# Attention maxima of a head: one bank, then the other two banks in one reduction

**Trace summary.** How to read it: one execution, slowest core, us unless ns; L and a number is a source line. 1 busy time by engine, 2 the same in 40 slices (tenths; PEclk the granted TensorE clock), 3 DMA queues, 4 the chain that set the end, 5 groups by cost and what they waited for, 6 DMA issues and landing times.

```text
span 627.4 us, 7512 instructions
## 1 busy us (share of the span) xinstructions
PE 431.4 (69%) x2157; PEld 271.2 (43%) x2157; DVE 427.7 (68%) x1050; ACT 264.9 (42%) x536; POOL 321.3 (51%) x313
## 2 busy tenths in 40 slices
PE   1999999904877877879787877789988885030000
PEld 1556657702424434434343433568777764030000
DVE  8999993184745656655589894477778788960294
ACT  0977771014356676765836355423212110020122
POOL 2677777478777777720000000007777777837312
PEclk9999996555557889786957666555555555555555
DMA  7200000000000000010000000020011111131002
GB/s 250 60 1 1 0 0 3 13 1 1 1 2 2 2 3 2 1 33 0 1 1 1 2 0 1 1 17 8 8 8 8 9 8 9 6 115 36 7 0 49
DMA packets 20528, 10.53 MB, mean 17 GB/s; under 512 B 15875, under 2 KB 19295, under 8 KB 20241
## 3 DMA queue, kind: packets, MB, share of 16 engines
q1 hardware_dynamic: 10449, 8.11, 4.5%
q0 software_dynamic: 9712, 1.91, 3.7%
q10 hardware_dynamic: 336, 0.18, 0.1%
HBM read 6.15 MB, written 3.93 MB: 16 GB/s over the span
## 4 chain that ended last, share of the span: by engine, by line
PE 36%; DVE 24%; POOL 15%; issue 13%; ACT 7%; DMA 2%; POOLq 1%; ACTq 0%; DVEq 0%
POOL last_edges L566 11%; PE ps L760 7%; PE ps L870 5%; PE ps L875 4%; PE ps L815 4%; POOL ends L624 3%; PE ps L740 3%; PE ps L864 3%; DVE negmax L1421 3%; PE ps L821 2%; DVE hot_lo L1518 2%; DVE adst_e L1509 2%; DVE big L1507 2%; PE ps L731 2%; PE ps L728 1%
## 5 line engine op out<-in xcount | busy, mean ns | idle before, releaser
L617 POOL DMA_INDIRECT state<-node_rows,src_idx x96 | 98.1, 1022 | 178.7 <-DMA node_rows<-tab 149.7
L606 POOL DMA_INDIRECT exchange<-lane_list,slot_i x104 | 105.0, 1010 | 32.2 <-issue 31.3
L1421 DVE TENSOR_REDUCE negmax<-ps 125x1 f32<-125x375 f32 x192 | 92.9, 540 | 36.9 <-PE ps L821 29.6
L566 POOL DMA_INDIRECT last_edges<-member x72 | 75.7, 1051 | 37.5 <-issue 21.6
L815 PE MATMUL ps<-big 64*125 64x375 bf16 x192 | 59.1, 408 | 10.5 <-ACT big L1019 8.4
L875 PEld LDWEIGHTS ps<-w2s,tok_x 128*125 128x125 f32 x192 | 47.4, 332 | 39.5 <-ACT tok_x L1051 22.3
L925 ACT ACTIVATE state<-ps 64x375 f32<-64x375 f32 x112 | 53.6, 478 | 15.8 <-PE ps L682 14.2
L875 PE MATMUL ps<-w2s,tok_x 128*125 128x64 f32 x192 | 43.7, 401 | 22.8 <-ACT tok_x L1051 22.1
L821 PE MATMUL ps<-big 64*125 64x375 bf16 x168 | 52.6, 416 | 8.6 <-DVE negmax L1421 8.2
L1019 ACT ACTIVATE big<-ps 125x1125 f32<-125x1125 f32 x40 | 44.5, 1111 | 23.7 <-PE ps L815 23.2
L870 PE MATMUL ps<-add_in,w1s 65*128 (+1 forms) x64 | 49.2, 882 | 0.0
(11 more groups left out here) (299 smaller groups left out, 878.1 us busy)
## 6 DMA issues: line engine op xcount, KB each, us to landing
exchange<-lane_list,slot_i POOLq DMA_INDIRECT x104
state<-node_rows,src_idx POOLq DMA_INDIRECT x96, 2.4
last_edges<-member POOLq DMA_INDIRECT x72, 2.1
big<-in_gat_dst SPq DMA_DIRECT2D x1, 1024.0 KB, 7.1
big<-in_gat_src SPq DMA_DIRECT2D x1, 1024.0 KB, 9.7
big<-maxT SPq DMA_DIRECT2D x64, 1.5 KB
upper_rows<-big SPq DMA_DIRECT2D x1, 843.8 KB
edge_rows<-big SPq DMA_DIRECT2D x1, 843.8 KB
```

The source lines that it names most:

```text
L566: pool.indirect_dma_start(out=last_edges, out_offset=bass.IndirectOffsetOnAxis(ap=tgt_slot_i[:, c:c + 1], axis=0), in_=tgt_val[:, c:c + 1] ...
L606: pool.indirect_dma_start(out=exchange, out_offset=bass.IndirectOffsetOnAxis(ap=slot_i[:, c:c + 1], axis=0), in_=lane_list[:, c:c + 1], in ...
L617: pool.indirect_dma_start(out=got[:, c, :], out_offset=None, in_=node_rows, in_offset=bass.IndirectOffsetOnAxis(ap=src_idx[:, c:c + 1], ax ...
L1421: v.tensor_reduce(negmax[0:P, t:t + 1, head], ps[0:P, bank + t, 0:L], AX, ALU.max, negate=True).then_inc(max_done, 1)
```

**Timings so far.**

- median of 3 runs: 628.36 us (624.47 to 629.42)
- profiled execution, its own time: 629.27 us
- its span: 627.4 us
- busy: TensorE, VectorE, ScalarE, GpSimd: 431.4, 427.7, 264.9, 321.3 us
- reductions of the maxima (L1421): 192, mean 540 ns, 92.9 us busy, 36.9 us idle before them
- granted TensorE clock, mean: 0.674

**Computes.**

```python
q = (x @ Wq + bq).reshape(B, N, H, hd)            # B 8, N 375, H 8, hd 8
scores = jnp.einsum('bihd,bjhd->bhij', q, k) / jnp.sqrt(jnp.asarray(hd, x.dtype))
scores = scores + col_bias[None, :, None, :]
attn = jax.nn.softmax(scores, axis=-1)
out = jnp.einsum('bhij,bjhd->bihd', attn, v).reshape(B, N, D)
```

**Modification.** The three banks of a head are reduced in two instructions: bank 0 alone, banks 1 and 2 together. The counts of the two semaphores, `score_full` and `max_done`, become two per head. The scores of bank 0 and of bank 1 wait each for one of the reductions; the score of bank 2 has no wait of its own, since it follows that of bank 1.

```diff
@@ before the first turn, TensorE
-                        if k > 1:
-                            pe.wait_ge(max_done, KT * (k - 2) + t + 1)
+                        if k > 1 and t < 2:
+                            pe.wait_ge(max_done, 2 * (k - 2) + t + 1)
...
-                        mm.then_inc(score_full, 1)
+                        if t != 1:
+                            mm.then_inc(score_full, 1)
@@ a step of a turn, TensorE
-                                pe.wait_ge(max_done, (b + 1) * (KT * H) + (KT * (k - 1) + t + 1))
+                                if t < 2:
+                                    pe.wait_ge(max_done, (b + 1) * (2 * H) + (2 * (k - 1) + t + 1))
...
-                                mm.then_inc(score_full, 1)
+                                if t != 1:
+                                    mm.then_inc(score_full, 1)
@@ VectorE
             def maxima(n, head, bank):
-                for t in range(KT):
-                    v.wait_ge(score_full, n * KT + (t + 1))
-                    v.tensor_reduce(negmax[0:P, t:t + 1, head], ps[0:P, bank + t, 0:L], AX, ALU.max, negate=True).then_inc(max_done, 1)
+                v.wait_ge(score_full, n * 2 + 1)
+                v.tensor_reduce(negmax[0:P, 0:1, head], ps[0:P, bank, 0:L], AX, ALU.max, negate=True).then_inc(max_done, 1)
+                v.wait_ge(score_full, n * 2 + 2)
+                v.tensor_reduce(negmax[0:P, 1:KT, head], ps[0:P, bank + 1:bank + KT, 0:L], AX, ALU.max, negate=True).then_inc(max_done, 1)
```

More of the change, by code:

```diff
@@ L809, in turn @@
                         if isinstance(b, int) and b == 0 and k == 0:
-                            pe.wait_ge(max_done, KT * H)
+                            pe.wait_ge(max_done, 2 * H)
                         if k in (0, H // 2):
@@ L1388, in cut_maxima @@
             def cut_maxima(g, b):
-                v.wait_ge(max_done, b * (KT * H) + KT * (4 * g + 4))
+                v.wait_ge(max_done, b * (2 * H) + 2 * (4 * g + 4))
                 high, low = (nparts[0:P, g, :, :, :, c] for c in range(MAX_PARTS))
```

**Outcome.** New time over old: 1.0124, so slower.

The changed kernel took 633.49 us (median of 4 runs, 632.09 to 638.04), the kernel before 626.41 us in the same rounds; the ratio is 1.0124 with a 95% interval of 1.008 to 1.0167. The profiled execution took 638.04 us, with a span of 636.2 us and a mean granted clock of 0.662; the one before took 629.27 us at 0.674. So the profiled pair is 8.8 us apart. This is more than the medians differ by (7.1 us), since the profiled execution of the change was the slowest of its four.

The account below looks back on a forecast made before the run. It took no engine as full in the attention stage, with TensorE's issue order tying the engines. Held heads +5, other heads +1 and saved reductions -1.6 gave about +4 us on 628.4; it predicted 632 us, range 625.5 to 639.

Parts of the forecast that it names:

- The direction and its mechanism: Attention stage, TensorE's order: second bank free about 0.4 us later, so a held head's exponential starts 0.4 us later; kernel slower.
- The gain: VectorE, one reduction fewer per head: 0.1 us less each, 6 us over 64 heads, only 1.6 us possibly on the path.
- the direct delay: Heads held by VectorE in the attention stage: 12 or so, each exponential 0.4 us later, adding 5 us.
- The premise that no engine is full there: Attention stage: in a stretch of 26 us TensorE is busy 20.3 us and VectorE 17.1.
- the 1 us that the sum added for the other heads: Heads not held: maxima 0.1 to 0.4 us later, mostly hidden by a step's 3.4 us; perhaps 1 us added.
- The rise of 4 us that it summed: Whole kernel: +5 +1 -1.6, about +4 us on 628.4.
- its likeliest class, within 1%: Whole kernel's time: within 1% given chance 0.72, slower by over 1% 0.25, faster by over 1% 0.03.
- The prediction's way to a faster kernel: Held heads paced by VectorE's queue: later exponential absorbed, 0.1 us off each of some 30 heads, 625.5 us; no separate chance.

**Why the prediction was right, and which term was missing.**

The main cause of the 1.24% is the late release of the second PSUM bank to TensorE, which now waits for a reduction of two banks. With three reductions kept and only TensorE's wait made as coarse as in the change, the kernel took 635.75 us, a ratio of 1.0123, where the change itself gives 1.0124. With only VectorE's wait made coarse the ratio was 0.998. With the merged reduction kept, but the two last transposed scores issued ahead of the score that waits, it fell to 1.0031; the same order with three reductions gave 0.9969, so the merge then costs 0.5% in place of 1.24%. Half of the cost or somewhat more thus came through the exponential, whose last operand stood behind the late bank.

**The direction and its mechanism were right.** The prediction said that the third transposed score stands behind the score of the second bank, that this bank comes free 0.4 us later, and that the exponential comes later by as much. The trace shows 2.06 us from the first reduction to the exponential in a held head (one that waits for VectorE's maxima), 1.69 before.

**The gain was sized right as an instruction, not as time.** The merged reduction takes 933 ns, estimated at 0.93 us; a head takes 1.39 us from the first start to the last end, 1.45 before, where 1.37 was estimated. The sum took off 1.6 us for it in the turns where VectorE is busiest. The Trainium skill, in Vector Engine (DVE) Microarchitecture Reference, section 5.2, gives 1.0417 ns per column and some 75 ns for each instruction in a queue; an estimate by it is that one instruction less saves 75 ns per head. The trace, with 60 ns, agrees roughly. In no turn is this saving seen in the time: the two busiest take 32.1 and 29.7 us, before 32.1 and 29.3.

**The step that failed is the direct delay, "12 x 0.4 = 5 us".** It took 12 held heads and let each push back everything behind it. Some 8 heads had their exponential 0.2 to 0.6 us later, not 12, and where the clock is the same in both traces this is given back within the turn: 27.2 and 27.3 us, 27.2 and 27.2, 32.1 and 32.1 for the fourth to the sixth turn. The premise that no engine is full there was read from a mean over 26 us; in the fourth turn TensorE, mostly at half clock, is busy all of the three steps behind the held head (2.70, 4.03 and 4.49 us before). The likely reading is that this queued work absorbs the delay: after, the first of these steps takes 2.50 us. No run tried this by itself. Taken by the turns of the profiled pair, this term is at most 1.4 us, not 5, with the 1 us that the sum added for the other heads in it.

**The term left out is TensorE's clock.** The second turn takes 29.7 us at a granted clock of 0.71, before 25.8 at 0.87; the third 27.1 at 0.81 in place of 23.6 at 1.00. These 7.4 us are most of the 8.8 us between the profiled executions. Over the second to the fifth turn the same 629 matmuls keep TensorE busy 91.2 us, before 83.6, and its idle time is the same (20.2 and 20.3 us). A turn that keeps the full clock takes some 3.6 us less than one in which it falls to half, since its blocks of products with V keep TensorE always busy. Over the runs the clock is lower too, but its mean over the kernel carries only part of the rise. It was 0.6795 over 25 runs of the kernel before and 0.671 over the 4 of the change (one at 0.662, the others at 0.673 to 0.675), and a straight line through those 25 runs gives 5.2 us for 0.01 of clock, so 4.4 of the 7.9 us by which the means differ. At a mean of 0.674 the kernel before took 629.2 to 629.5 us and the change, at 0.673 to 0.675, 632.1 to 634.9. With three reductions and TensorE's wait alone coarse, the mean was 0.6705, in the same rounds 0.674 for the kernel before: 1.7 us by that line, where the means differ by 6.7. The mean doesn't tell in which steps the clock was low, and that matters: in that kernel's profile the first step of the last turn, in which TensorE is always busy, takes 5.04 us at 0.50, before 3.87 at 0.69. So how the rise divides between the clock and the wait itself is known for the profiled pair alone.

So the forecast of 632 us came near the measured 633.49 us partly by luck, since two errors cancel: by the profiled pair the direct term was too large, and the clock was absent. The rise of 4 us that it summed was half of the measured one, and its likeliest class, within 1%, wasn't met.

**What stays open.** That the coarse wait costs the time is shown by the runs, and in the profiled pair the time lies in slower matmuls; how the wait brings the low clock is not shown, and with one profile for each kernel neither is how often it does. In the held step of the second turn TensorE idled 1.72 of 3.47 us, before 1.34 of 3.05, both at full clock, and in both the clock fell in the next step; before it was back sooner. The Trainium skill, in TensorE: Matmul & The Clock Gate, section "A second HAM failure mode: psum-queue depth-cycling", tells of a kernel whose clock swings because TensorE idles briefly between groups of matmuls on PSUM banks in turn. The 0.38 us more of idle time is in line with it, but no run here held all else equal and changed the idle time alone. Two added reductions in one head of the first turn left the time as it was (ratio 1.0007), but VectorE had idle time there and no exponential moved, so this says nothing of a shift of TensorE's work.

**The other side.** The prediction's way to a faster kernel was that VectorE paces the held heads, so that the shorter reductions show. In the two turns with the owner work, where VectorE is busiest, the lengths were 32.1 and 29.3 us before and 32.1 and 29.7 after: no gain.

**What to carry to other kernels.**

A merged reduction is also a merged release: before saving an instruction's fixed cost, look at what stands in the producer's in-order queue behind the wait that now ends later, and move what others wait for (here the last operand of the exponential) ahead of it. Here that brought the merged kernel from 1.0124 to 1.0031, not below the kernel before. In a stage where TensorE's granted clock goes up and down, compare traces turn by turn with the clock beside each turn: in the profiled pair a later exponential cost nothing where the clock stayed the same, and 3.5 to 3.9 us in a turn where clock was lost with it.

**What the runs showed of the hardware.**

The time of one and the same kernel followed the granted clock from run to run: the kernel before took 620.37 us at a mean of 0.692 and 631.5 to 631.7 us at 0.670. A reduction over two PSUM banks in one instruction (750 columns, 933 ns) took 386 ns more than one over a single bank (375 columns, 547 ns): 1.03 ns for each column more, as in a reduction of 1024 columns of another tile (1.21 us, 1.02 ns for each column more). The same matmuls take longer at the lower clock, so TensorE's busy time for a fixed count tells what the clock cost: 83.6 us for 629 matmuls at a mean of 0.87, 91.2 us at 0.79.
